# Attended rows turned by transposing DMAs, and the output projection, adapter and normalisation moved to later places

## The edit

Before, PE turned the attended rows `o` of block A by eight float32 transposes into PSUM in the later part of the slot, ACT and DVE split the PSUM banks into `ot`, and the output projection closed the slot. Now ACT and DVE split `o` as rows into `o_rows`, one transposing DMA on SP's queue writes `ot`, and the projection is done after the first k product of the next slot, for the block that is then Bb. Its result goes to bank 6 and is added to `xr` in that slot. The transposes of x1 and y change places behind the second k product, `adapter_h` and `adapter_out` move behind the first and second v products, and `route` waits for x1's split, as it uses the same bank. The layer norm is done at the head of DVE's next slot. Stores, the order of ACT, and the power on POOL follow.

```diff
-        ot = sb("ot", [P, 2, HP, 2, P], F16)
+        o_rows = sb("o_rows", [P, 2, 2, HD], F16)
+        ot = sb("ot", [P, 2, 2, HP, P], F16)
...
+        def turn_rows(sp, g, b):
+
+            A = earlier(g, b, 1)
+            if not alive(A):
+                return
+            ab = A[1] % 2
+            before_a = earlier(*A, 2)
+            if before_a:
+                wait(sp, att_mm, before_a[0], before_a[1] + 1)
+            else:
+                sp.wait_ge(fold_lo.sem, 32)
+            wait(sp, o_lo, A[0], A[1] + 1)
+            sp.dma_start(ot[:, ab].rearrange("p h k t -> p (h k) t"), o_rows[:, ab].rearrange("p h n -> p (h n)"),
+                         transpose=True).then_inc(ot_in[ab].sem, 16)
...
-                wait(pe, x1_done, before_b[0], before_b[1] + 1)
+                wait(pe, o_done, before_b[0], before_b[1] + 1)
...
-        def o_transposes(pe, t, c):
-            g, b = t
-            wait(pe, o_done, g, b + 1)
-            if c:
-                wait(pe, x1_lo, c[0], c[1] + 1)
-                c3 = earlier(g, b, 2)
-                if c3:
-                    wait(pe, exp_done, c3[0], c3[1] + 1)
-            for h in range(HP):
-                last = pe.transpose(bank[5 + h // 4][:, (h % 4) * P:(h % 4) * P + P], o[:, b % 2, h * P:h * P + P], ident)
-            last.then_inc(o_tr.sem, 1)
-
         def att_out(pe, t):
             g, b = t
-            wait(pe, o_lo, g, 2 * b + 2)
-            three_passes(pe, bank[3][:], [(lambda h, k=k: ot[:, b % 2, k, h, :], lambda h, k=k: wo[:, k, h, :])
+            wait(pe, ot_in[b % 2], g, b // 2 + 1)
+            before_b = earlier(g, b, 2)
+            if before_b:
+                wait(pe, y_copied, before_b[0], before_b[1] + 1)
+            three_passes(pe, bank[6][:], [(lambda h, k=k: ot[:, b % 2, h, k, :], lambda h, k=k: wo[:, k, h, :])
                                           for k in range(HP)]).then_inc(att_mm.sem, 1)
 
         def x1_transposes(pe, t):
             g, b = t
             wait(pe, x1_done, g, b + 1)
-            wait(pe, o_lo, g, 2 * b + 2)
+            before_b = earlier(g, b, 2)
+            if before_b:
+                wait(pe, exp_done, before_b[0], before_b[1] + 1)
             for c in range(CH):
                 last = pe.transpose(bank[5][:, c * P:c * P + P], xr[:, b, c * P:c * P + P], ident)
...
-                wait(pe, o_lo, n1[0], 2 * n1[1] + 2)
+                wait(pe, x1_done, n1[0], n1[1] + 1)
...
                 k_or_v(pe, g, b, 0)
+            if Bb:
+                att_out(pe, Bb)
             if A:
                 kv_products(pe, A)
+            if heavy:
+                k_or_v(pe, g, b, 1)
+            if C:
+                y_transposes(pe, C)
             if Bb:
                 x1_transposes(pe, Bb)
-            if C:
-                y_transposes(pe, C)
-            if heavy:
-                k_or_v(pe, g, b, 1)
             if A:
                 attend(pe, A)
-            if Bb:
-                adapter_h(pe, Bb)
-            if C:
-                route(pe, C)
             if heavy and b == 0:
                 for i in range(HP):
                     q_block(pe, g, i)
+            if C:
+                if Bb:
+                    wait(pe, x1_lo, Bb[0], Bb[1] + 1)
+                route(pe, C)
             if heavy:
                 k_or_v(pe, g, b, 2)
-            if A:
-                o_transposes(pe, A, Bb)
+            if Bb:
+                adapter_h(pe, Bb)
+            if heavy:
+                k_or_v(pe, g, b, 3)
             if Bb:
                 adapter_out(pe, Bb)
             if C:
                 count(pe, C)
-            if heavy:
-                k_or_v(pe, g, b, 3)
-            if A:
-                att_out(pe, A)
...
-            if Bb:
-                wait(act, x1_tr, Bb[0], Bb[1] + 1)
-                act.activation(x1t[:, :, 0, :], four(bank[5][:]), ACT.Copy).then_inc(x1_hi.sem, 1)
             if A:
                 wait(act, kv_mm, A[0], A[1] + 1)
                 for q in range(2):
                     act.activation(kv[:, A[1] % 2, 0, 4 * q:4 * q + 4, 0:65], bank[2 + q][:, 0:260].rearrange("p (h c) -> p h c", c=65),
                                    ACT.Copy, scale=1.0 / 16).then_inc(kv_hi.sem, 1)
+            if heavy:
+                k_hi_half(1)
             if C:
                 wait(act, y_tr, C[0], C[1] + 1)
                 act.activation(yt[:], bank[6][:], ACT.Copy).then_inc(y_copied.sem, 1)
-            if heavy:
-                k_hi_half(1)
             if Bb:
-                wait(act, h_mm, Bb[0], Bb[1] + 1)
-                act.activation(hf[:], bank[7][:, 0:P], ACT.Relu, bias=b1[:, Bb[1] % 2:Bb[1] % 2 + 1],
-                               scale=1.0 / WS).then_inc(h_done.sem, 1)
-            if C:
-                wait(act, max_done, C[0], C[1] + 1)
-                act.activation(ex, bank[5][:, 0:8], ACT.Exp, bias=neg_max, accum_out=total).then_inc(exp_done.sem, 1)
+                wait(act, x1_tr, Bb[0], Bb[1] + 1)
+                act.activation(x1t[:, :, 0, :], four(bank[5][:]), ACT.Copy).then_inc(x1_hi.sem, 1)
+            if A:
+                ab = A[1] % 2
+                wait(act, o_done, A[0], A[1] + 1)
+                before_a = earlier(*A, 2)
+                if before_a:
+                    wait(act, ot_in[ab], before_a[0], before_a[1] // 2 + 1)
+                act.activation(o_rows[:, ab, 0, :], o[:, ab, :], ACT.Copy).then_inc(o_hi.sem, 1)
             if heavy and b == 0:
                 for i in range(HP):
                     wait(act, q_mm, g, i + 1)
                     act.activation(phq[:, i, 0, :], bank[i % 2][:], ACT.Relu).then_inc(q_hi.sem, 1)
                     if isinstance(g, int) and g == 0:
                         piece_hi(act, 6 + i // CH, (i % CH,))
+            if C:
+                wait(act, max_done, C[0], C[1] + 1)
+                act.activation(ex, bank[5][:, 0:8], ACT.Exp, bias=neg_max, accum_out=total).then_inc(exp_done.sem, 1)
             if heavy:
                 v_hi_half(0)
-            if A:
-                wait(act, o_tr, A[0], A[1] + 1)
-                for i in range(2):
-                    act.activation(ot[:, A[1] % 2, 4 * i:4 * i + 4, 0, :], four(bank[5 + i][:]), ACT.Copy).then_inc(o_hi.sem, 1)
+            if Bb:
+                wait(act, h_mm, Bb[0], Bb[1] + 1)
+                act.activation(hf[:], bank[7][:, 0:P], ACT.Relu, bias=b1[:, Bb[1] % 2:Bb[1] % 2 + 1],
+                               scale=1.0 / WS).then_inc(h_done.sem, 1)
             if heavy:
                 v_hi_half(1)
...
+            if C:
+                cb = C[1] % 2
+                link(r_done, C)
+                link(ad_mm, C)
+                dve.scalar_tensor_tensor(r[:, cb, :], bank[2][:], 1.0 / WS, r[:, cb, :], ALU.mult, ALU.add).then_inc(s_done.sem, 1)
+                link(s_done, C)
+                dve.bn_stats(stats[:], r[:, cb, :]).then_inc(st_done.sem, 1)
+                link(st_done, C)
+                take_wait()
+                dve.bn_aggr(mv[:], stats[:]).then_inc(mv_done.sem, 1)
+                link(mv_done, C)
+                dve.tensor_scalar(var_e[:], mv[:, 1:2], 1e-5, None, ALU.add).then_inc(var_done.sem, 1)
+                dve.wait_ge(arow_in[cb].sem, arow_in[cb].after(C[0], C[1] // 2 + 1))
+                prev = earlier(*C, 2)
+                if prev:
+                    wait(dve, tok_out[cb], prev[0], prev[1] // 2 + 1)
+                dve.scalar_tensor_tensor(y[:, cb, :], r[:, cb, :], mv[:, 0:1], arow[:, cb, E:2 * E],
+                                         ALU.subtract, ALU.mult).then_inc(y_c.sem, 1)
+                link(rstd_done, C)
+                link(y_c, C)
+                dve.scalar_tensor_tensor(y[:, cb, :], y[:, cb, :], rstd[:, 0:1], arow[:, cb, 2 * E:3 * E],
+                                         ALU.mult, ALU.add).then_inc(y_done.sem, 1)
             if heavy:
                 k_lo_half(0)
             if Bb:
-                link(x1_hi, Bb)
-                dve.tensor_tensor(x1t[:, :, 1, :], four(bank[5][:]), x1t[:, :, 0, :], ALU.subtract).then_inc(x1_lo.sem, 1)
+                link(xb_done, Bb)
+                link(att_mm, Bb)
+                dve.scalar_tensor_tensor(xr[:, Bb[1], :], bank[6][:], 1.0 / (QS * 16), xr[:, Bb[1], :],
+                                         ALU.mult, ALU.add).then_inc(x1_done.sem, 1)
...
+            if Bb:
+                link(x1_hi, Bb)
+                dve.tensor_tensor(x1t[:, :, 1, :], four(bank[5][:]), x1t[:, :, 0, :], ALU.subtract).then_inc(x1_lo.sem, 1)
             if A:
 
                 ab = A[1] % 2
...
                 for src, norm, dst in attended(ab):
                     last = dve.tensor_tensor(dst, src.rearrange("p (h c) -> p h c", c=65)[:, :, 0:64], repeated(norm, 2, 64), ALU.mult)
                 last.then_inc(o_done.sem, 1)
+                link(o_hi, A)
+                dve.tensor_tensor(o_rows[:, ab, 1, :], o[:, ab, :], o_rows[:, ab, 0, :], ALU.subtract).then_inc(o_lo.sem, 1)
```

(78 more changed lines are left out.)

## The program it belongs to

```python
phi_q, phi_k = relu(q @ RF), relu(k @ RF)            # per head, q/k/v from cond(x)
kv    = einsum('bhnr,bhnd->bhrd', phi_k, v)
out   = einsum('bhnr,bhrd->bhnd', phi_q, kv) / (einsum('bhnr,bhr->bhn', phi_q, phi_k.sum(2)) + 1e-6)
x     = x + out.reshape(b, n, 1024) @ W_out + b_out   # the output projection
h     = relu(x @ W1[lang] + b1[lang])                 # the adapter
z     = x + h @ W2[lang] + b2[lang]
y     = layernorm(z) * gamma[lang] + beta[lang]
probs = softmax(y @ router_w)                         # top 2 of 8 experts
x     = x + experts(y, probs)
```

## The kernel as it stood

| | |
|---|---|
| median of 3 runs | 2962.78 us (2960.73 to 2963.0) |
| profiled execution, its own time | 2964.95 us |
| span in the profile | 2963.1 us |
| PE busy | 2827.5 us (95%) |
| DVE busy | 1879.4 us (63%) |
| ACT busy | 1157.9 us (39%) |
| POOL busy | 808.0 us (27%) |
| attention slots, from the first k product to the last | about 765 to 1626 us |
| PE busy in each 100 us from 800 to 1400 us | 100.00 us |
| DVE busy in the same stretches | 55.7 to 62.6 us |

### Its profile

How to read it: one execution, slowest core, us unless ns; L and a number is a source line. 1 busy time by engine, 2 the same in 40 slices (tenths; PEclk the granted TensorE clock), 3 DMA queues, 4 the chain that set the end, 5 groups by cost and what they waited for, 6 DMA issues and landing times. The chain is left out here.

```text
span 2963.1 us, 50170 instructions
## 1 busy us (share of the span) xinstructions
PE 2827.5 (95%) x19668; PEld 1656.9 (56%) x19668; DVE 1879.4 (63%) x4159; ACT 1157.9 (39%) x2259; POOL 808.0 (27%) x887
## 2 busy tenths in 40 slices
PE   6999999997899999999998399999999999999998
PEld 3454555543555555555555266666666666666665
DVE  6566666665556556556556476767676767766663
ACT  6443334433433233323322244444444444444441
POOL 2444443333134325234334211111111111111100
PEclk9999999999999999999999599999999999999999
DMA  4001101000523223223222443435443444444431
GB/s 172 29 15 43 44 29 43 15 15 29 192 90 104 85 77 114 76 82 109 75 73 87 115 127 90 117 81 120 91 115 94 103 100 107 96 99 107 101 68 15
DMA packets 190572, 247.75 MB, mean 84 GB/s; under 512 B 132304, under 2 KB 133024, under 8 KB 185600
## 3 DMA queue, kind: packets, MB, share of 16 engines
q1 hardware_dynamic: 154368, 153.92, 17.7%
q0 software_dynamic: 26752, 73.83, 10.5%
q10 hardware_dynamic: 9216, 16.78, 1.5%
HBM read 175.24 MB, written 42.34 MB: 73 GB/s over the span
## 5 line engine op out<-in xcount | busy, mean ns | idle before, releaser
L2049 PE MATMUL e_bank<-e_w,e_hh 128*128 128x512 f16 x3072 | 725.5, 379 | 1.7 <-DVE e_ys L2145 1.4
L2003 PE MATMUL e_bank<-e_xs,e_w 128*128 128x256 f16 x5376 | 655.4, 274 | 49.1 <-DMA e_xs<-e_x_rows 40.5
L2003 PEld LDWEIGHTS e_bank<-e_xs,e_w 128*128 128x128 f16 x5376 | 526.7, 98 | 198.4 <-DMA e_xs<-e_x_rows 41.9
L2049 PEld LDWEIGHTS e_bank<-e_w,e_hh 128*128 128x128 f16 x3072 | 299.9, 98 | 285.0 <-DVE e_ys L2145 3.3
L2197 POOL COPY e_take<-e_slot_sb 128x4 int32<-128x4 int32 x16 | 3.8, 241 | 870.3 <-DVE e_x_rows L1985 866.2
L2133 DVE CAST e_hh<-e_hf 128x512 f16<-128x512 f32 x256 | 109.0, 426 | 152.1 <-ACT e_hf L2103 89.1
L887 POOL TENSOR_TENSOR c_acc<-c_acc,c_lagged 128x448 f32<-128x448 f32 (+6 forms) x224 | 170.9, 763 | 120.5 <-DVE c_lagged L783 105.3
L2135 DVE TENSOR_TENSOR e_hh<-e_hf,e_hh 128x512 f16<-128x512 f32 x256 | 177.3, 693 | 8.8
L86 PE MATMUL a_bank<-a_wk,a_ct 128*128 128x512 f16 x768 | 176.0, 379 | 0.0
L86 PE MATMUL a_bank<-a_wv,a_ct 128*128 128x512 f16 x768 | 175.9, 379 | 0.0
L86 PE MATMUL a_bank<-a_wo,a_ot 128*128 128x512 f16 x768 | 172.9, 382 | 0.7 <-DVE a_ot L1638 0.7
(11 more groups left out here) (274 smaller groups left out, 4793.4 us busy)
## 6 DMA issues: line engine op xcount, KB each, us to landing
e_stage<-in_experts_dram SPq DMA_DIRECT2D x128, 512.0 KB, 3.7
c_xt_in<-in_x_t_dram SPq DMA_DIRECT2D x8, 1024.0 KB, 7.6
c_x_in<-in_x_dram SPq DMA_DIRECT2D x8, 1024.0 KB, 4.8
cond_t<-c_prod_h SPq DMA_DIRECT2D x8, 1024.0 KB, 3.8
a_ct<-cond_t SPq DMA_DIRECT2D x32, 256.0 KB, 4.1
a_xr<-in_x_dram SPq DMA_DIRECT2D x32, 256.0 KB, 3.6
out_dram<-a_xo ACTq DMA_DIRECT2D x32, 256.0 KB, 2.0
tokens<-a_y ACTq DMA_DIRECT2D x32, 256.0 KB, 2.0
```

Source lines behind the costliest of these rows:

```text
L2003: last = pe.matmul(out, w1[:, j, a, c, w, :], xs[:, k, b, x, c, :], start=(start and n == 0), stop=(n == 5), skip_group_check=not start)
L2049: last = pe.matmul(bank[4 + q][:], hh[:, f % 4, a, q * P:q * P + P], w2[:, f, w, :], start=(f == 0 and i == 0), stop=(f == FC - 1 and i == 2))
```

## Timing with the edit

The edit cost 0.64% of the run time.

| | before | after |
|---|---|---|
| median | 2962.89 us (2960.73 to 2964.86, 4 runs) | 2982.17 us (2978.46 to 2984.72, 4 runs) |
| ratio, 95% interval | | 1.0064 [1.0047, 1.0082] |
| span of the profiled run | 2963.1 us | 2979.5 us |
| slot without q, start to start | 21.50 us | 22.00 us |
| slot with q | 42.22 us | 41.64 us |

The drain is what is left of the pipeline when the last block has its k and v: block 31 still has to be attended, adapted and routed. The changed kernel is 0.6% slower. The transposes are gone, and each slot without q is longer all the same. Here is the PE timeline of one such slot after (start, duration, engine, line; in brackets idle time and what ended it); it runs from one first k product, at 1153.11, to the next, at 1175.10.

A forecast was written before the change was run, and what follows sets the result against it. TensorE was taken to set the pace, with VectorE's in-order list making it wait. 2963 + 20 (slots without q) - 3 (slots with q) + 3 (drain) gave 2983, taken as 2980 us for small operations fitting into waits; range 2944 to 3012.

The forecast's parts named there:

- The gain from the transposes: TensorE, each slot: removing eight float32 transposes frees 0.87 us, 28 us over 32 slots, all on the path.
- The wait in a slot without q: Adapter's second product: TensorE stands 1.7 us for VectorE's list; slot 0.85 us longer, times 24 is +20 us.
- The slots with q: Eight slots hide VectorE's chain behind the q products, winning 0.87 us each less about 0.5: -3 us.
- The wait at the third q product: In slots with q: costs about 0.5 us of the 0.87 us won in each.
- The transposing DMA: 512 KB before the projection: estimated 5 us against some 6.9 us available, costing nothing in steady state.
- The drain: End of the pipeline: the transposing DMA costs about 3 us there.
- The other side: VectorE's small operations and halves fit into gaps, TensorE never stands: 2940 us; faster by over 0.2% given 0.25.

## Afterwards

### Why the prediction was right, and where its terms were not

**Direction and time.** Forecast was 2980 us, slower, and 2982.17 us was measured. The main cause of the outcome is the one that was named. The split of the attended rows put ScalarE's copy and VectorE's 1024-wide half, one after the other, into VectorE's in-order list, ahead of what TensorE needs next. So TensorE stands 1.36 us in each slot without q, while the removed transposes had held it 0.87 us. Part of the 1.36 us (0.74) is taken ahead of the router's products, which wait for x1's split; that split now stands in the same list, behind the second k product.

Three runs bear this out. With the router's products in another bank, so that they need not wait for x1's split, that wait vanished and the slot stayed at 22.00 us: the wait had moved to the adapter's second product. With the low half of the rows behind routing's small operations, and ScalarE's exponential ahead of the row copy, the slot fell to 21.36 us and the kernel took 2966.33 us, no different from before the change. With both it was 20.78 us a slot and 2954.52 us, 0.3% faster than before the change. The second part of the loss is the drain, the steps that are left when the last block has its k and v; it is 9.1 us longer. By the trace that is more than the slots' net loss of 5.2 us, in which the slots without q lose 10.4 us and the others win 5.2 us.

**The gain from the transposes** was put at 0.87 us in each of 32 slots. In a slot without q it is real: 21.50 - 0.87 + 0.74 + 0.62 (the two waits) gives 21.99 us, and 22.00 us was measured. With both waits nearly gone, the slot was 20.78 us, close to the 20.63 us that 21.50 - 0.87 leaves.

**The wait in a slot without q** was put at 1.7 us and is 1.36 us. VectorE's list from the end of the second k product to the adapter's second product was summed to 10.1 to 10.3 us, and it is 9.8 us (1164.6 to 1174.39). No single operation makes the difference. The k and x1 low halves are done after 2.3 us and not 2.6, the rows' own half holds the list 1.14 us and not 1.3, v's low half 0.60 us and not 0.7; the wait for ScalarE's copy is 1.12 us where 1.0 was estimated. The normalisation (1.9 us) and routing's small operations with the adapter's halves (2.6 us) came as forecast. So it is +0.49 us a slot in place of +0.85. And only 21 of the 24 slots without q are full ones; the three others, at the start and the end of the phase, became 1.2 us shorter together. That makes +10 us where +20 was forecast.

**The slots with q** were to win 0.37 us each and won 0.57 us. The wait at the third q product was put at 0.5 us and costs 0.40 us by starts (0.23 in brackets). Seven such slots win 4.0 us.

**The transposing DMA** was put at 5 us and landed in 3.7 us. That it costs nothing in steady state held for the changed kernel, where TensorE waited 0.4 us for it in the whole phase, with 6.43 us from its issue to the projection in the slot read here. With both edits that distance is 4.3 us, and in one of 21 slots TensorE lost 1.2 us to it.

**The drain** was the step that failed: +3 us forecast, from the DMA's latency, +9.1 us measured, and the DMA isn't what it waits for. From the last `kv_products` to the last projection it is 3.95 us more, as the projection now stands in TensorE's list behind `adapter_out` of the block before, which waits 3.83 us for VectorE's list. From there to the last `adapter_out` it is 3.33 us more, and from there to y 1.83 us more, as the norm comes behind the count's operations and its power behind GpSimd's slot stores. With the normalisation put back early in the drain alone the last of these fell by 1.68 us, and the drain as a whole by 2.5 us. The other 6.6 us were not taken apart step by step (the two edits to the slots together left a drain of 38.8 us, 4.7 us less), but the trace shows where most of the 3.33 us go. VectorE, before and then after, at the last block's adapter:

```profile
1627.26 0.17 DVE L1591 TENSOR_REDUCE a_small<-a_bank 128x1 f32<-128x8 f32 x1 [1.78 <-PE a_bank L1423]
1627.35 0.22 DVE L1594 CAST a_ht<-a_hf 128x128 f16<-128x128 f32 x1
```

```profile
1638.71 0.17 DVE L1644 TENSOR_REDUCE a_small<-a_bank 128x1 f32<-128x8 f32 x1 [1.97 <-PE a_bank L1435]
1640.81 0.22 DVE L1678 CAST a_ht<-a_hf 128x128 f16<-128x128 f32 x1
```

The adapter's halves start 2.10 us after the reduction and not 0.09, because routing's small operations now stand between. And the router's products just ahead of it ran at the lower level of TensorE's clock, 1.2 GHz and not 2.4 (PE before, then after):

```profile
1626.22 1.01 PE L1423 MATMUL a_bank<-a_wr,a_yt 128*128 128x8 f32 x8
```

```profile
1636.79 1.87 PE L1435 MATMUL a_bank<-a_wr,a_yt 128*128 128x8 f32 x8 [1.47 <-DVE a_x1t L1619]
```

That is 0.86 us more. The mean granted clock in the drain is 0.76 before and 0.63 after, when TensorE had stood for longer in it; no run changed the clock alone.

**The total** came out 2 us from the forecast by luck. Two errors nearly cancelled: slots +5 us in place of +17, drain +9 us in place of +3. About 2 us of span, that no slot or drain shows, and 3 us more between the medians than between the profiles did the rest; and the forecast had taken 3 us off its own sum for small operations in gaps that were not used.

**The other side**, 2940 us with the small operations in gaps, did not come: in that order they are serial. The run with the low half of the rows later shows that there was a gap to use, the 1.06 us of ScalarE's row copy, through which VectorE's list waited.

### What to carry to other kernels

Work taken from the busiest engine is worth its time only if what replaces it doesn't lengthen the in-order list of the engine that feeds the next step: sum that list from the last common event to the operation waited for, and compare it with the busy engine's own work over the same stretch. Where one engine's copy feeds another's, put independent small operations between the two. Two waits that hang on one chain aren't two costs, and removing the earlier one alone can bring nothing. When a transfer's source is written later to close such a gap, look at the slack that the transfer keeps: here it went from 6.4 us to 4.3 us for a transfer of 3.7 us, and TensorE began to wait for it in places. In a pipelined loop, count the drain step by step too, as an operation that moves "half a slot later" for nothing in the steady state is paid in full there.

### What the runs showed of the hardware

An SBUF-to-SBUF transposing DMA of 512 KB lands in 3.7 us (the median of 32, from issue to landing) and occupies SyncE's queue for 1.3 to 1.7 us. Not each of them is that quick: with both edits, the projection that waited for one started 5.5 us after its issue. These DMAs raised the traffic from 247.75 to 264.49 MB and the busy share of the DMA engines between 1000 and 1100 us from 0.30 to 0.39, and no matmul, copy or vector operation of the slots named here got longer by more than 0.1 us. The plain 256 KB stores of the same phase did land later, 2.6 and 2.9 us where it was 2.0; they also moved in their lists, and no run tells the two apart. Halving the elements of the same transfer doesn't halve its time: the expert phase's 256 KB take 3.5 us before and 3.3 us after.

The eight router products take 1.01 us at the 2.4 GHz level of TensorE's clock and 1.87 us at 1.2 GHz. In the steady slots after the change the granted clock stayed at 1.00 though TensorE stood 1.36 us in each; in the drain, with single waits of up to 5.5 us, its mean was 0.63.
